# Overlapped attention batches, rank-ordered adding gathers and early slot weights in an adaLN transformer block

### What does this kernel compute?

```python
    h = _layernorm(x, axis=-1) * (1 + ca) + sa
    x = x + ga * _L0_attn_ref(h, ...)
    h = _layernorm(x, axis=-1) * (1 + cb) + sb
    x = x + gb * _L0_ffn_ref(h, ...)
    # inside _L0_ffn_ref:
    probs = jax.nn.softmax(logits.astype(jnp.float32), axis=-1)
    top_vals, top_idx = jax.lax.top_k(probs, K)
    top_vals = top_vals / jnp.maximum(top_vals.sum(-1, keepdims=True), 1e-09)
    y = jnp.einsum('eni,eih->enh', jax.nn.silu(g) * u, w_down)
    routed = jnp.einsum('enh,ne->nh', y, comb)
    return (routed + sg * shared).reshape(orig)
```

### Which lines change?

Three things change. In the attention stage, the loop over batches is unrolled, and the last head of a batch carries the norming, turning and projections of the coming batch. The first five heads of a batch carry the second norm, the turning and the router of the batch before. The output weights wo are kept once in float32 and split into high and low parts by POOL for each group of 4 heads, in every batch, instead of once in the setup.

In the shared stage, each scattered row carries its 16 combine weights behind its 512 values, so a row has 528. At the end of that stage, the weights of each slot are loaded again and reduced by POOL to one weight per row. The routed stage multiplies by it in its VectorE product.

The combine stage is gone. A token's four slots are ordered by expert, as ranks 0 to 3, and y overwrites xs. An adding gather for rank 0 (1, 2) may start once expert 12 (13, 14) is stored; the one for rank 3 starts after the last slot.

```diff
-        def steps(eng, b, step):
+        def steps(b, step, eng, ahead_of_groups=None):
+            last_batch = b == B - 1
             step(b, 0, 0, first=True)
             for j in range(1, HG + 1):
-                step(b, j, j)
+                step(b, j, j, rows_of=b - 1 if b > 0 else None)
+            if ahead_of_groups:
+                ahead_of_groups(b)
             with eng.Fori(1, NG - 1) as g:
                 for j in range(1, HG + 1):
                     step(b, g * HG + j, j, out=(j == 1))
             for j in range(1, HG + 1):
-                step(b, (NG - 1) * HG + j, j, last=(j >= HG - 1), tail=(j == HG), ending=True, out=(j == 1))
+                step(b, (NG - 1) * HG + j, j, last=(j >= HG - 1), tail=(j == HG), out=(j == 1),
+                     coming=None if last_batch else b + 1, ending=True)
+
...
+            def split_out(b, k, j, h):
+                first = at_head(b, k) - j
+                head = bass.ds(k - j + h, 1)
+                raw = t["wo_full"][:, head, :].rearrange("p a n -> p (a n)")
+                if h == 0:
+                    hold(pool, out_mm, first + 1, passed)
+                nc.gpsimd.tensor_copy(wo_hi[:, h, :], raw).then_inc(wo_ready, 1)
+                hold(pool, wo_ready, first * 2 + 2 * h + 1, passed)
+                nc.gpsimd.tensor_tensor(wo_lo[:, h, :], raw, r32(wo_hi[:, h, :]), ALU.subtract).then_inc(wo_ready, 1)
...
+                if b > 0 and first:
+                    for i in range(2):
+                        modulate(b - 1, i)
+                if rows_of is not None:
+                    if j == 1:
+                        for i in range(2, TT):
+                            modulate(rows_of, i)
+                    rows_low(rows_of, j - 1)
+                if coming and ending and j == 2:
+                    normalize_one(coming)
+                if j == 2:
+                    split_out(b, k, j, 0)
+                    split_out(b, k, j, 1)
+                if j == 3:
+                    split_out(b, k, j, 2)
+                    split_out(b, k, j, 3)
+                if tail and coming:
+                    h_low(coming, 3)
+                    for tile in range(TT):
+                        add_tile(b, k, tile)
+                    normalize_two(b, 0)
+                    keys_full(coming)
+                    rope_low(coming, 0, 0)
+                    keys_low(coming)
+                    for i in range(1, TT):
+                        normalize_two(b, i)
...
+            def latents_and_queries(b, some):
+                for m in some:
+                    project(b, m)
+                pe.wait_ge(lat_lo, b * 4 + 2)
+                rope_query(b, 0, 0)
+                project(b, 4)
+                content_query(b, 0, 0)
+
+            def step(b, k, j, first=False, last=False, tail=False, ending=False, out=False, rows_of=None, coming=None):
...
+                if tail:
+                    if coming:
+                        turn_x(coming, (2, 3))
+                    for i in range(TT):
+                        turn_probs(b, k - 1, old, i)
+                    context(b, k - 1)
+                    if coming:
+                        project(coming, 0)
+                    project_out(b, k)
+                    if coming:
+                        latents_and_queries(coming, (1, 2, 3))
+                    else:
+                        for i in range(TT):
+                            turn_rows(b, i, S0 + i)
+                            if i > 0:
+                                if i > 1:
+                                    pe.wait_ge(logits_ready, b * TT + i - 1)
+                                router(b, i - 1)
+                        pe.wait_ge(logits_ready, b * TT + TT - 1)
+                        router(b, TT - 1)
+                    return
...
+                    turn_rows(rows_of, j - 1, ROWS)
+                if last and coming:
+                    turn_x(coming, (0, 1))
+                if not first:
+                    turn_probs(b, k - 1, old, 0)
+                score(b, k, cur, 1, first)
...
+            for (first, mask), weights in zip(mask_parts, row_weights):
+                count = mask.shape[1]
+                sp.dma_start(weights, d["xs"][first * P:(first + count) * P, H:XW].rearrange("(s p) e -> p s e", p=P)
+                             ).then_inc(row_weights_loaded, 16)
...
+            pool.wait_ge(mask_ready, len(mask_parts))
+            pool.wait_ge(row_weights_loaded, 16 * len(mask_parts))
+            picks = 0
+            for (first, mask), weights in zip(mask_parts, row_weights):
+                nc.gpsimd.tensor_tensor(mask, mask, weights, ALU.mult).then_inc(pick_done, 1)
+                picks += 1
+                pool.wait_ge(pick_done, picks)
+                width = E // 2
+                while width > 1:
+                    nc.gpsimd.tensor_tensor(mask[:, :, 0:width], mask[:, :, 0:width], mask[:, :, width:2 * width],
+                                            ALU.add).then_inc(pick_done, 1)
+                    picks += 1
+                    pool.wait_ge(pick_done, picks)
+                    width //= 2
...
+            def add_rows(i, rank, done):
+                nc.gpsimd.indirect_dma_start(
+                    acc[:, i, :], None, d["xs"],
+                    bass.IndirectOffsetOnAxis(ap=t["rank_slot"][:, i, rank:rank + 1], axis=0),
+                    compute_op=ALU.add).then_inc(done, 16)
+
+            for rank in range(TOPK - 1):
+
+                e = E - TOPK + rank
+                for par in range(2):
+                    count = pool.value_load(t["stores_done"][0:1, par, e:e + 1], min_val=0, max_val=SLOTS_ALL // 2 + 1)
+                    hold(pool, y_stored[par], count * 16 + SEED, passed)
+                if rank >= 1:
+                    pool.wait_ge(ranked, 16 * NT * rank)
+                for i in range(NT):
+                    add_rows(i, rank, ranked)
+            for par in range(2):
+                after(pool, y_stored[par], (LAST + 2 - par) // 2 * 16)
+            pool.wait_ge(ranked, 16 * NT * (TOPK - 1))
+            for i in range(NT):
+                if i >= R:
+                    pool.wait_ge(summed, 2 * (i - R) + 1)
+                add_rows(i, TOPK - 1, last_ranked[i % R])
...
-                nc.vector.tensor_tensor(act[:, 0:IM], silu[:, :], ps[:, U + 2 * par + 1, 0:IM], ALU.mult).then_inc(
-                    act_ready, 1)
+                nc.vector.scalar_tensor_tensor(act[:, 0:IM], ps[:, U + 2 * par + 1, 0:IM], t["slot_weight"][:, bass.ds(j, 1)],
+                                               silu[:, :], ALU.mult, ALU.mult).then_inc(act_ready, 1)
...
+                b = i // TT
+                dve.wait_ge(last_ranked[i % R], 16 * (i // R + 1))
+                nc.vector.tensor_tensor(acc[:, i, 0:H], acc[:, i, 0:H], gb[:, b, :], ALU.mult).then_inc(summed, 1)
+                dve.wait_ge(summed, 2 * i + 1)
+                out = x1[b // 2][:, b % 2, i % TT, :]
+                nc.vector.tensor_tensor(out, out, acc[:, i, 0:H], ALU.add).then_inc(summed, 1)
```

More of the change, by code:

```diff
@@ L525, in _ @@
         def _(sp):
[L526 to L552, removed]
-                for row in range(2):
[L554 to L574, removed]
+            def load_head(b, h):
+                hold(sp, qc_mm, 1 + b * NH + max(0, h - 1), passed)
+                sp.dma_start(r32(head_w[:, h % 2, :, :].rearrange("p s c -> p (s c)")),
+                             r32(d["head_w"][h])).then_inc(head_loaded[h % 2], 16)
@@ new lines, in load_xn, with blank @@
+            def load_xn(b):
+                sp.dma_start(xn[:, :, :], d["x"][b].rearrange("(t p) n -> p t n", p=P)).then_inc(xn_loaded, 16)
+            def blank(b, part):
+                each = XS_SLOTS // B // 4
+                first = (b * 4 + part) * each * P
+                sp.dma_start(d["xs"][first:first + each * P].rearrange("(p s) (c n) -> p (s c) n", p=P, n=ZW),
+                             zeros[:, :].unsqueeze(1).to_broadcast([P, each * 2 * KC, ZW])).then_inc(blank_stored, 16)
@@ new lines, in _ @@
+            load_xn(0)
+            for b in range(B):
+                load_head(b, 0)
+                load_head(b, 1)
+                if b == 0:
+                    load_gates(b)
+                    load_x(b)
+                    load_mod2(b)
+                    sp.wait_ge(normed_T, KC)
+                    load_xn(1)
+                    for h in range(2, 9):
+                        load_head(b, h)
+                else:
+                    load_head(b, 2)
+                    sp.wait_ge(gated_ready, 1 + b * NH)
+                    load_gates(b)
+                    store_x1(b - 1)
+                    load_head(b, 3)
+                    sp.wait_ge(xn_ready, normed_two(b - 1) + TT)
+                    sp.wait_ge(x1_stored, 16 * b)
+                    load_x(b)
+                    load_head(b, 4)
+                    store_rows(b - 1)
+                    for i in range(TT):
```

(248 more changed lines are left out.)

691 lines of the change are left out of this document (345 added, 346 removed).

### What did one profiled run look like?

How to read it: one execution, slowest core, us unless ns; L and a number is a source line. 1 busy time by engine, 2 the same in 40 slices (tenths; PEclk the granted TensorE clock), 3 DMA queues, 4 the chain that set the end, 5 groups by cost and what they waited for, 6 DMA issues and landing times. The chain is left out here.

```text
span 2204.4 us, 33396 instructions
## 1 busy us (share of the span) xinstructions
PE 1905.3 (86%) x9908; PEld 1630.4 (74%) x9909; DVE 1145.0 (52%) x2875; ACT 622.5 (28%) x1444; POOL 695.9 (32%) x685
## 2 busy tenths in 40 slices
PE   5769996899869998799967999999899999999900
PEld 4358885788757886588856788887799999999900
DVE  2637775577647766477764644434322222222247
ACT  0224442344314433244421111111222222222200
POOL 1222123112131122212131055510755454540066
PEclk9879997899979999699988999999899999999955
DMA  8551013501162110711127033400643444422277
GB/s 266 185 152 37 29 41 105 144 30 36 37 184 63 36 48 10 218 37 36 41 72 271 29 139 120 154 32 6 230 156 122 152 157 157 157 76 76 72 246 239
DMA packets 169620, 242.53 MB, mean 110 GB/s; under 512 B 94297, under 2 KB 96217, under 8 KB 166830
## 3 DMA queue, kind: packets, MB, share of 16 engines
q1 hardware_dynamic: 147528, 163.60, 23.3%
q0 software_dynamic: 13296, 68.17, 8.7%
q10 hardware_dynamic: 8698, 9.51, 1.5%
HBM read 155.49 MB, written 85.75 MB: 109 GB/s over the span
## 5 line engine op out<-in xcount | busy, mean ns | idle before, releaser
L65 PE MATMUL ps_routed<-wt_hi,h_tile_hi 128*128 x632 | 211.7, 335 | 10.4 <-DVE h_tile_lo L1789 4.9
L592 POOL TENSOR_TENSOR qr_lo<-qr_full,qr_hi 128x512 fp32r<-128x512 f32 x64 | 83.3, 1301 | 398.5 <-DVE qr_hi L942 398.5
L67 PE MATMUL ps_routed<-wt_hi,h_tile_lo 128*128 x632 | 204.5, 324 | 0.0
L66 PE MATMUL ps_routed<-wt_lo,h_tile_hi 128*128 x632 | 204.4, 323 | 0.0
L651 ACT ACTIVATE pt_hi<-ps_attn 128x128 fp32r<-128x128 f32 (+3 forms) x256 | 111.0, 436 | 255.2 <-PE ps_attn L766 255.2
L657 ACT ACTIVATE probs<-ps_attn,nmx 128x128 f32<-128x128 f32 (+3 forms) x256 | 135.1, 528 | 150.1 <-DVE nmx L961 150.1
L608 POOL TENSOR_TENSOR xt<-xt,gated 128x512 f32<-128x512 f32 x64 | 82.3, 1286 | 261.3 <-DVE gated L1053 261.3
L1695 POOL TENSOR_TENSOR wt_lo<-raw,wt_hi 128x704 fp32r<-128x704 f32 (+1 forms) x105 | 156.5, 1522 | 0.0
L1796 DVE TENSOR_TENSOR act<-silu,ps_routed 128x352 f32<-128x352 f32 x79 | 41.2, 522 | 221.4 <-PE ps_routed L67 221.4
L958 DVE CUSTOM_DVE_ANT_0 ps_attn<-ps_attn,mask 128x128 f32<-128x128 f32 (+3 forms) x256 | 127.2, 497 | 52.3 <-PE ps_attn L67 46.9
L65 PE MATMUL ps_shared<-h_hi,gu_hi 128*128 128x512 f32 x352 | 137.8, 391 | 11.7 <-POOL gu_lo L1272 11.7
(11 more groups left out here) (253 smaller groups left out, 5125.0 us busy)
## 6 DMA issues: line engine op xcount, KB each, us to landing
raw<-in_w_exp POOLq DMA_DIRECT2D x14, 2176.0 KB, 8.9
head_w_in<-scratch_head_w SPq DMA_DIRECT2D x64, 384.0 KB, 3.0
scratch_xs<-zeros SPq DMA_DIRECT2D x4, 5120.0 KB, 27.4
rows_in<-scratch_xs SPq DMA_DIRECT2D x80, 256.0 KB, 2.6
scratch_y<-y SPq DMA_DIRECT2D x79, 256.0 KB, 2.0
wmod<-in_wmod ACTq DMA_DIRECT2D x6, 1024.0 KB, 8.1
scratch_head_w<-head_w SPq DMA_DIRECT2D x16, 384.0 KB, 2.7
xn<-in_x SPq DMA_DIRECT2D x5, 1024.0 KB, 6.6
```

Source lines behind the costliest of these rows:

```text
L65: nc.tensor.matmul(out, w_hi, x_hi, start=start, stop=False)
L66: nc.tensor.matmul(out, w_hi, x_lo, start=False, stop=False)
L67: return nc.tensor.matmul(out, w_lo, x_hi, start=False, stop=stop)
L592: nc.gpsimd.tensor_tensor(qr_lo[:, par, :], qr_full[:, :], r32(qr_hi[:, par, :]), ALU.subtract).then_inc(qr_lo_ready, 1)
```

### How fast was the old version?

| what | us |
|---|---|
| the profiled execution's own time | 2206.4 |
| its span | 2204.4 |
| PE busy (share) | 1905.3 (86%) |
| DVE busy | 1145.0 (52%) |
| ACT busy | 622.5 (28%) |
| POOL busy | 695.9 (32%) |
| mean of 16 DMA queues | 110 GB/s |

### What happened to the run time?

The edit saved 3.3% of the run time.

The changed kernel took 2129.72 us, the median of 4 runs (2128.72 to 2130.20), against 2202.83 us before (2198.97 to 2205.78). The ratio is 0.9669, with a 95% interval of 0.9651 to 0.9686. The forecast was 2057 us with a range of 2025 to 2100 us: the direction was right, but the gain is 73 us instead of 148 us.

A forecast was written before the change was run, and what follows sets the result against it. The prediction took TensorE as the limit within batches, starved at seams and almost idle in the tail. Gains of 75 (seams), 10 (ending, setup, routed entry) and 63 us (tail) took 2205 to 2057 us, range 2025 to 2100.

The forecast's parts named there:

- The tail, forecast at 45 us and a gain of 63: After the last slot: 108 us with TensorE almost idle shrinks to about 45 us, with only 16 gathers left, returning 63 us.
- 25 us back from each of three seams, 75 us: Between batches TensorE starves, losing 36 us a seam; the next batch's turning and projections return 25 us at each inner seam.
- 10 us from the ending, the setup and the entry into the routed stage: Last batch's ending gains perhaps 5 us; setup and entry into the routed stage together gain another 5 us.
- 75 + 10 + 63: Sum of gains from seams, from ending, setup and routed-stage entry, and from the tail: 148 us, so 2205 becomes about 2057.
- The slot weights should hide.: End of the shared stage: preparing slot weights costs no time, since scattering ends well before that stage does.
- The way to end slower: POOL's splitting of wo delays every head, 160 us.: In attention, in-order POOL work delays each of 64 heads by 2.5 us, giving about 2217 us; slower had chance 0.03.

### Why the prediction missed

The measured outcome, 2129.7 us against 2202.8, is in the profiled executions a gain of 132 us, of which 56 us were given back. The main cause of the gain is what was forecast. The tail behind the last slot fell from 105.3 to 44.2 us, since only one of four rounds of gathers is left there, and the seams between batches were filled. The main cause of the shortfall is the zeroing of the slots. Written in 264-byte pieces during the last four heads of each batch, it held up the head weights in the same queue. With the same bytes cut into 192-byte pieces and nothing else changed, the kernel took 2090.8 us, 39 us less, and the attention stage went from 996.1 to 958.2 us. These two ran in different sets of runs, and 264-byte pieces are not always equally slow: repeated later, the changed kernel took 2103.9 us, with 8.1 instead of 30.7 us of waits for head weights. But in the set of the 192-byte run itself, two kernels with 264-byte pieces, each with some other work left out, took 2113.4 and 2111.2 us. So the cause is shown, and the 39 us hold for the slow writing of the first set. In the set of the repeat, a kernel with quick zeroing and little splitting of wo was 19.4 us quicker; less the 6.3 us of the splitting, that is an estimated 13 us for the zeroing.

- **The tail, forecast at 45 us and a gain of 63.** It measured 44.2 us, a gain of 61.1. The total held, partly by luck: the last 16 gathers were priced like plain ones, 18 us of issue, and took 26.6 us, since each adding gather takes 1.66 us there instead of 1.13. The rest of the tail was cheaper than forecast, 17.6 instead of 27 us; the waits of the rounds of four for VectorE came to 0.8 us:

```profile
L2055 POOL DMA_INDIRECT acc<-scratch_xs,rank_slot x16 | 26.6, 1662 | 38.4 <-DMA scratch_xs<-y 33.6 <-issue 3.4 <-DVE acc L2191 0.8
```

- **25 us back from each of three seams, 75 us.** With the zeroing out of the way, the attention stage is 61.8 us shorter than before. 3 us of this are the last batch's ending, so a seam gave 19.5 us: right in kind, more than a quarter too large, which is 16 us over three seams. TensorE still waits at the seam, for normed rows from POOL (3.8 us in three waits) and for products of VectorE. With 192-byte pieces its windows there are these:

```profile
300.00:320.00 20.00, 16.92 (x98) 13.91 (x96) 14.93 (x47) 9.15 (x23) 10.51 (x7) 1.00 0.13 41
320.00:330.00 10.00, 7.83 (x34) 7.13 (x35) 4.91 (x15) 3.71 (x10) 5.22 (x6) 0.66 0.00 0
330.00:340.00 10.00, 4.85 (x31) 3.72 (x31) 9.08 (x21) 4.73 (x11) 7.08 (x6) 0.88 0.00 0
```

- **10 us from the ending, the setup and the entry into the routed stage.** The first score came 9 us earlier and the ending gave 3. The sum held.
- **The step that failed: the sum had only these gains, "75 + 10 + 63", and no term for what the change moved or made slower.** Three costs were missing. The first and largest is the zeroing, 38 us. The change moved it into the last heads and cut it to 264 bytes, and the forecast priced none of its traffic. What the move alone costs, without the cut to 264 bytes, was not tried. The second is the routed stage, 14 us. The product with a weight takes 584 ns on the path of each of 79 slots where the plain one took 522, and TensorE's issue waits came with it; without the weight the stage was 7 to 10 us shorter. The rest came late in the stage, where the adding gathers ran. The third is the shared stage, 4 us: its one long wait, for POOL's low part of the gate and up weights, grew from 11.7 to 14.5 us, and it got more VectorE steps for the ranks; no run tried these by themselves. With the 16 us of the seams, these costs make up the 72 us by which the profiled gain of 76 fell short of 148; the small differences of the other terms cancel.
- **"The slot weights should hide."** They did: POOL finished them at 1483 us, and the last matmul of the shared stage started at 1511 us.
- **The way to end slower: POOL's splitting of wo delays every head, 160 us.** It did not happen. With seven eighths of the columns left out, and quick zeroing in both kernels, the time fell by 6.3 us, across two sets of runs.

The routed stage in windows of 50 us, first before the change and then after, in the middle of the stage and while the gathers run:

```profile
1821.00:1871.00 50.00, 49.57 (x293) 45.41 (x292) 12.81 (x22) 15.29 (x30) 19.09 (x20) 1.00 0.47 166
2021.00:2071.00 50.00, 49.59 (x293) 45.39 (x292) 12.96 (x22) 15.10 (x30) 0.00 (x0) 1.00 0.23 79
```

```profile
1792.00:1842.00 50.00, 48.93 (x287) 44.64 (x286) 12.84 (x21) 14.59 (x29) 22.35 (x21) 1.00 0.47 168
1992.00:2042.00 50.00, 46.04 (x266) 41.39 (x265) 11.89 (x20) 13.71 (x27) 37.72 (x26) 1.00 0.99 196
```

Six instructions of 293 are lost in the middle, and 27 where gathers fill the DMA engines to 0.99. Without the slot weight in the product, the middle of the stage kept 290 in 50 us, and two windows with the gathers still had only 286 and 280. So the second loss is not the product's alone; that the gathers cause it was argued from these windows and not tried by itself.

Issuing the zeroing from another engine than the loads might not have kept them apart. The Trainium skill says in "DMA: Bandwidth & Descriptors", section "Issuing engines are not separate DMA queues", that all DMAs run on the same 16 engines, whoever issues them. No run here issued them from two engines; the trace shows only that they collide in one queue, where a load of head weights took up to 26.3 us beside the zeroing and 3.4 us at the median.

### What carries over to other kernels?

Price each DMA that a change moves or re-cuts, by its landing time and not by its bytes, and ask which later load stands behind it in the queue; a transfer that nobody waits for can still stop every engine. Compare that landing time with the interval at which such DMAs are issued: when they pile up, each one's landing time holds a wait for the one ahead. When a row gets a few more values, check the length into which the row is then cut: here 264-byte pieces cost two to three times what 192- or 256-byte pieces did. Repeat a changed kernel beside its variants, since here the changed kernel varied by 26 us between sets where the one before stayed within 3.

### What did the runs show of the hardware?

Writing zeros from on-chip memory to device memory took 21 ns a piece of 256 bytes, 24 ns of 192, 36 ns of 352, but 53 to 64 ns of 264 (landing time of one DMA, times 16 engines, over its pieces; for 264 bytes, of the first zeroing DMA of each batch, which has none ahead of it).

The Trainium skill says in "DMA: Bandwidth & Descriptors", section "Specifications", that below 512 bytes a transfer falls short of line rate, since the engine then reads, modifies and writes. All four lengths lie below it, and they differ among themselves: a piece of 264 bytes took longer than one of 352. No run here wrote zeros in pieces of 512 bytes or more. The rate of the 264-byte pieces differed between sets of runs (20.1 to 20.6 us and 17.1 to 18.2 us for the first zeroing DMA of a batch in the same kernel), and that of the 192-byte pieces did not (10.4 us at the median in both sets).
